# Moving the first sweep's additions, row statistics and normalisations behind other slabs, in smaller pieces

### What does this kernel compute?

```python
h = maximum(layernorm(x), 0)
x = x + h @ W_self.T + (adj @ h) @ W_neigh.T + b
h = maximum(layernorm(x), 0)
h = relu(adj @ (h @ W1) + b1)
h = relu(adj @ (h @ W2) + b2)
x = x + h
```

### What was edited?

In the first pair of blocks the statistics of chunk 1's rows stand behind slabs 3 to 8 instead of 4 to 11, the square root and the reciprocal come three slabs earlier, and the normalisation is cut into five pieces behind slabs 11 to 15 instead of two pieces of four rows-of-128 behind 14 and 15. In the third chunk the work on chunk 1's output moves from slabs 9 to 21 to slabs 17 to 23. In the later chunks the addition `first_output` moves from slab 7 to 9, the statistics from one piece behind slab 8 to two behind 10 and 11, and the rest two or so slabs later. In the last 16 slabs of chunk 7 `first_output` comes one slab earlier, the statistics are cut in three, and the normalisation comes one slab later. No instruction is added or taken out; only places and the order between slabs differ.

```diff
--- before.py
+++ after.py
@@ -106,6 +106,9 @@
     return 2 * CHUNKS if c == 0 else CHUNKS if c == 2 else 2 if c < 2 * CHUNKS else 1
 
 
+LATE_STATS = {7: range(0, 3), 9: range(3, 6), 10: range(6, SLABS)}
+
+
 HALF_CHUNK = range(SLABS // 2), range(SLABS // 2, SLABS)
 
 
@@ -136,6 +139,9 @@
 STATS_AT = {1: 0, 2: 1, 3: 2, 5: 3, 6: 4, 7: 5, 9: 6, 10: 7}
 NORM_AT = {5: 0, 6: 1, 8: 2, 9: 3, 10: 4, 11: 5, 12: 6, 13: 7}
 PAIR = 2 * SLABS
+
+SECOND_STATS = {3: range(0, 1), 5: range(1, 3), 6: range(3, 5), 7: range(5, 7), 8: range(7, SLABS)}
+SECOND_NORM = {11: range(0, 2), 12: range(2, 4), 13: range(4, 6), 14: range(6, 7), 15: range(7, SLABS)}
 
 
 def g_count(sweep, j, kind):
@@ -471,10 +477,10 @@
                     if b == 0:
                         if u == 1:
                             norm_x(1, 0, HALF_CHUNK[1])
-                        if u == 13:
+                        if u == 10:
                             deviation(2, range(SLABS))
-                        if u >= 14:
-                            norm_x(2, 1, HALF_CHUNK[u - 14])
+                        if u in SECOND_NORM:
+                            norm_x(2, 1, SECOND_NORM[u])
                     elif b + 1 < CHUNKS:
                         if u == 1:
                             deviation(ln_unit(b + 1), range(SLABS))
@@ -494,25 +500,25 @@
                             deviation(ln1_unit(0), range(SLABS))
                         if 7 <= slab <= 14:
                             norm_x1(0, range(slab - 7, slab - 6))
-                        if slab == 16:
+                        if slab == 21:
                             deviation(ln1_unit(1), range(SLABS))
-                        if 18 <= slab <= 21:
-                            norm_x1(1, range(2 * slab - 36, 2 * slab - 34))
+                        if 22 <= slab <= 23:
+                            norm_x1(1, HALF_CHUNK[slab - 22])
                     else:
                         if slab == 5:
                             save_side(c - 1)
-                        if slab == 10:
+                        if slab == 13:
                             deviation(ln1_unit(c - 1), range(SLABS))
-                        if 12 <= slab <= 15:
-                            norm_x1(c - 1, range(2 * slab - 24, 2 * slab - 22))
+                        if 14 <= slab <= 15:
+                            norm_x1(c - 1, HALF_CHUNK[slab - 14])
                     if c == CHUNKS - 1:
                         late = slab - late_slab
                         if late == 3:
                             save_sum(c)
-                        if late == 9:
+                        if late == 11:
                             deviation(ln1_unit(c), range(SLABS))
-                        if 11 <= late <= 14:
-                            norm_x1(c, range(2 * late - 22, 2 * late - 20))
+                        if 12 <= late <= 15:
+                            norm_x1(c, range(2 * late - 24, 2 * late - 22))
                 else:
                     if slab == 5 and not ends_with_extra(c - 1):
                         save_side(c - 1)
@@ -655,14 +661,14 @@
                     if b == 0:
                         if u == 0:
                             row_shift(1, HALF_CHUNK[1])
-                        if 4 <= u <= 11:
-                            x_stats(1, range(u - 4, u - 3))
-                        if u == 11:
+                        if u in SECOND_STATS:
+                            x_stats(1, SECOND_STATS[u])
+                        if u == 8:
                             variance(2, range(SLABS))
-                        if u == 13:
+                        if u == 10:
                             row_shift(2, range(SLABS))
-                        if u >= 12:
-                            x_stats(2, range(2 * u - 24, 2 * u - 22))
+                        if 11 <= u <= 14:
+                            x_stats(2, range(2 * u - 22, 2 * u - 20))
                         if u == 15:
                             variance(3, range(SLABS))
                     else:
@@ -687,39 +693,42 @@
                             variance(ln1_unit(0), range(SLABS))
                         if slab == 6:
                             row_shift(ln1_unit(0), range(SLABS))
-                        if slab == 9:
+                        if slab == 17:
                             first_output(1)
-                        if slab == 10:
+                        if slab == 18:
                             x1_stats(1, HALF_CHUNK[0])
-                        if slab == 11:
+                        if slab == 19:
                             x1_stats(1, HALF_CHUNK[1])
                             variance(ln1_unit(1), range(SLABS))
-                        if slab == 17:
+                        if slab == 21:
                             row_shift(ln1_unit(1), range(SLABS))
-                        if slab == 19:
+                        if slab == 22:
                             base_plus_x(2)
-                        if slab == 21:
+                        if slab == 23:
                             add_base_bias(2)
                     else:
-                        if slab == 7:
+                        if slab == 9:
                             first_output(c - 1)
-                        if slab == 8:
-                            x1_stats(c - 1, range(SLABS))
+                        if slab == 10:
+                            x1_stats(c - 1, HALF_CHUNK[0])
+                        if slab == 11:
+                            x1_stats(c - 1, HALF_CHUNK[1])
                             variance(ln1_unit(c - 1), range(SLABS))
-                        if slab == 11:
+                        if slab == 13:
                             row_shift(ln1_unit(c - 1), range(SLABS))
-                        if slab == 12:
+                        if slab == 14:
                             base_plus_x(c)
-                        if slab == 14:
+                        if slab == 15:
                             add_base_bias(c)
                     if c == CHUNKS - 1:
                         late = slab - late_slab
-                        if late == 7:
+                        if late == 6:
                             first_output(c)
-                        if late == 8:
-                            x1_stats(c, range(SLABS))
+                        if late in LATE_STATS:
+                            x1_stats(c, LATE_STATS[late])
+                        if late == 10:
                             variance(ln1_unit(c), range(SLABS))
-                        if late == 10:
+                        if late == 11:
                             row_shift(ln1_unit(c), range(SLABS))
                 elif c > CHUNKS:
                     if slab == 2 and not ends_with_extra(c - 1):
```

### Where does the old version spend its time?

The page is one execution under the profiler, slowest core; times in us unless marked ns, Lnnn a source line. Parts: engine busy times, 40 slices in busy tenths (PEclk is TensorE's granted clock), DMA queues, the critical chain, the costliest instruction groups (busy, mean ns, idle before and its releaser), DMA issues.

```text
span 2194.1 us, 27224 instructions
## 1 busy us (share of the span) xinstructions
PE 2164.1 (99%) x9792; PEld 1792.2 (82%) x9792; DVE 1663.3 (76%) x1744; ACT 1418.0 (65%) x1552; POOL 18.4 (1%) x40
## 2 busy tenths in 40 slices
PE   7999999999999999999999999999999999999999
PEld 5888788888888888888788888888888888888887
DVE  7998888686776765765878686777787777777798
ACT  7988776675665654655767575666665666556575
POOL 0000000000000000000000000000000000000000
PEclk9999999999999999999999999999999999999999
DMA  9999787677666665665877676767676767778795
GB/s 356 365 352 341 286 309 288 242 300 272 242 249 234 233 230 191 251 254 201 309 268 286 246 284 245 273 259 269 249 293 258 269 245 291 268 275 307 293 354 204
DMA packets 84834, 600.32 MB, mean 274 GB/s; under 512 B 9424, under 2 KB 9424, under 8 KB 13584
## 3 DMA queue, kind: packets, MB, share of 16 engines
q1 hardware_dynamic: 80064, 579.90, 71.2%
q0 software_dynamic: 4688, 19.34, 2.4%
HBM read 590.81 MB, written 8.39 MB: 273 GB/s over the span
## 4 chain that ended last, share of the span: by engine, by line
PE 92%; DVE 5%; ACT 2%; issue 1%; DMA 1%; SPq 0%; DVEq 0%; ACTq 0%
PE lead_acc L822 50%; PE side_acc L822 26%; PE work_ps L822 13%; DVE a_rest L596 2%; PE work_ps L770 2%; ACT a_high L439 1%; DMA a_ring<-in_adj_t 1%; DVE g_rest L600 1%; DVE stats L539 1%; PE side_acc L770 1%; ACT h_all L401 0%; DVE x_buf L589 0%; PE work_ps L763 0%; DVE mean_var L548 0%; DVE o_buf L632 0%
## 5 line engine op out<-in xcount | busy, mean ns | idle before, releaser
L596 DVE TENSOR_TENSOR a_rest<-a_ring,a_high 128x1024 fp32r<-128x1024 f32 x1104 | 1325.3, 1222 | 507.8 <-ACT a_high L439 497.9
L439 ACT ACTIVATE a_high<-a_ring 128x1024 fp32r<-128x1024 f32 x1104 | 1159.8, 1057 | 713.6 <-PE side_acc L822 590.2
L822 PE MATMUL lead_acc<-a_high,g_high 128*128 128x512 f32 x1760 | 548.2, 393 | 22.1 <-DVE g_rest L600 20.1
L822 PE MATMUL lead_acc<-a_rest,g_high 128*128 128x512 f32 x1760 | 542.7, 390 | 0.0
L822 PE MATMUL lead_acc<-a_high,g_rest 128*128 128x512 f32 x1760 | 542.4, 389 | 0.0
L822 PEld LDWEIGHTS lead_acc<-a_high,g_high 128*128 128x128 f32 x1760 | 326.5, 188 | 94.4 <-issue 20.6
L822 PEld LDWEIGHTS lead_acc<-a_rest,g_high 128*128 128x128 f32 x1760 | 330.7, 188 | 69.3
L822 PEld LDWEIGHTS lead_acc<-a_high,g_rest 128*128 128x128 f32 x1760 | 330.7, 188 | 69.2
L822 PE MATMUL side_acc<-a_high,g_high 128*128 128x512 f32 x880 | 271.8, 390 | 2.7 <-DVE a_rest L596 1.7
L822 PE MATMUL side_acc<-a_rest,g_high 128*128 128x512 f32 x880 | 271.1, 389 | 0.0
L822 PE MATMUL side_acc<-a_high,g_rest 128*128 128x512 f32 x880 | 271.0, 389 | 0.0
(11 more groups left out here) (48 smaller groups left out, 445.4 us busy)
## 6 DMA issues: line engine op xcount, KB each, us to landing
a_ring<-in_adj_t SPq DMA_DIRECT2D x552, 1024.0 KB, 4.9
x_rows<-x_buf POOLq DMA_DIRECT2D x8, 512.0 KB, 5.2
h_all<-in_adj_t POOLq DMA_DIRECT2D x4, 1024.0 KB, 5.9
part<-in_x_rows POOLq DMA_DIRECT2D x7, 512.0 KB, 7.7
out_rows<-o_buf POOLq DMA_DIRECT2D x7, 512.0 KB, 3.5
h_all<-x_rows POOLq DMA_DIRECT2D x6, 512.0 KB, 3.7
part<-in_x_rows SPq DMA_DIRECT2D x2, 256.0 KB, 2.9
out_rows<-o_buf SPq DMA_DIRECT2D x2, 256.0 KB, 2.0
```

Source lines behind the costliest of these rows:

```text
L439: nc.scalar.activation(a_high[:, u % DEPTH], slab_of(blk, u), ACT.Copy).then_inc(high_ready, 1)
L596: rest = nc.vector.tensor_tensor(a_rest[:, u % DEPTH], slab_of(blk, u), a_high[:, u % DEPTH].bitcast(F32), ALU.subtract)
L822: mm = nc.tensor.matmul(acc[:, cols(half)], w[:, g, u], a[:, u % DEPTH, cols(half)], start=opens and u == 0 and (w, a) == (g_high, a_high) ...
```

### What were the times without the change?

| what | before |
|---|---|
| time, median of 3 runs (lowest to highest) | 2197.14 us (2196.52 to 2198.57) |
| the profiled execution: its time, its span | 2195.87 us, 2194.1 us |
| PE (TensorE) busy | 2164.1 us, 99% |
| DVE (VectorE) busy | 1663.3 us, 76% |
| ACT (ScalarE) busy | 1418.0 us, 65% |
| granted TensorE clock | 1.00 in every stretch asked for |

### Faster or slower?

The kernel now needs 0.52% less time.

| what | before | after |
|---|---|---|
| time, median (lowest to highest) | 2197.12 us (2196.52 to 2198.57, 4 runs) | 2185.78 us (2185.61 to 2186.44, 4 runs) |
| ratio, 95% interval | | 0.9948 (0.9937 to 0.9960) |
| the profiled execution: its time, its span | 2195.87 us, 2194.1 us | 2185.91 us, 2184.1 us |
| PE busy; idle (span less busy) | 2164.1 us; 30.0 us | 2161.3 us; 22.8 us |

The change makes the kernel 11.3 us faster, 0.52%. In the profiled executions it is 10.0 us, of which 7.2 us are idle time of TensorE and 2.8 us are time that the profile counts as busy, although the instructions are the same. The profiled execution of before was itself 1.25 us under the median of its kernel.

The account below looks back on a forecast made before the run. TensorE was taken as the bound, busy 2164.1 of 2194.1 us, with 10.9 us idle to win. Third chunk 2.0, later chunks 3.2, late slabs 1.3 and first pair 1.0 sum to 7.5 us: 2189.6 us, range 2187.2 to 2192.6 us.

Parts of the forecast that it names:

- the work stood on slabs that feed one accumulator: Cause claimed for VectorE's late remainders: statistics and aggregation hold it 2.3 us there; shared slabs give both engines room.
- idle time taken as the price of a wait: Between 27 and 1100 us: the change can win only TensorE's idle time where the moved work stands, 10.9 us.
- the later chunks: Chunks between the third and the late slabs: some 3.6 us idle, 0.7 us a chunk; 3.2 us counted as won.
- The third chunk: Addition, statistics and normalisation move to shared slabs, where TensorE takes twice as long: 2.0 of 2.2 us won.
- The late slabs: Addition fills VectorE's 1.28 us idle time, statistics are cut; engines stay nearly full: 1.3 of 3.6 us won.
- The first pair: Earlier, split normalisation ends most of 1.6 us idle, doubled statistics cost some back: 1.0 us won.
- The loss that the prediction feared from doubled statistics: First pair: doubled statistics on slabs where VectorE just keeps pace cost back some of the 1.6 us; no separate size.
- The strongest case against: Fast slabs held equally by ScalarE or transfers; waits reappear, some 3 us won, 2194 us; within 0.2% given 0.12.

### Why was the prediction wrong in size, and right in place?

The forecast was 2189.6 us (range 2187.2 to 2192.6 us); measured were 2185.78 us against 2197.12 us, 11.3 us won where 7.5 us were forecast. The direction held, and so did the place of the gain; the price put on a wait didn't.

**The main cause.** In chunks 3 to 7 of the first sweep the addition and the row statistics stood behind slabs 7 and 8, so that VectorE was late with slabs 8 and 9. The change puts them behind slabs 9 to 11. From slab 8 on slabs are shared by two accumulators, TensorE works 2.7 us on each and VectorE forms a remainder in some 1.1 us, so VectorE gains a lead that the moved work then uses up. Both waits in each chunk disappear. With this part alone the kernel took 2190.74 us against 2197.13 us, 6.4 of the 11.3 us, and each of the five chunks became 1.28 to 1.31 us shorter. ScalarE's part of this work moved too and was not tried alone; before, ScalarE sat idle for 2.66 us there, waiting for the aggregation on VectorE, so it didn't hold the chunk up.

The prediction said that the work stood on slabs that feed one accumulator and would move to shared ones. In these chunks that is true of the addition alone. The statistics stood behind slab 8, the first shared one, and cost a wait there, because VectorE reached it without a lead.

**The step that failed: idle time taken as the price of a wait.** The prediction said that the change "can win only what TensorE idles where that work stands", 10.9 us in all, and gave the later chunks 3.2 of 3.6 us. They won 6.47 us. A wait costs its idle time and about 0.3 us besides, which the profile counts as busy. Of that, 0.16 us is the overlap of neighbouring matmul pairs that a wait takes away (records of 0.61 us, starts 0.45 us apart), and some 0.1 us a slower first pair behind it. The first row of six matmuls behind a wait took 1.65 us where 1.36 us is usual. With the statistics cut in two at their old places, one wait of 0.27 us went from each chunk and 0.57 us came back. For waits as short as 0.27 and 0.46 us this adds three quarters to the price: 0.46 + 0.27 + 2 x 0.28 = 1.29 us a chunk instead of 0.73 us. The total of 11.3 us is above the 10.9 us that the prediction took as the limit. Counting closes the sum nearly: between 27 and 1100 us the listed waits of TensorE went from 18 to 6 and the idle time from 10.9 to 3.3 us, and 7.6 + 12 x 0.28 = 11.0 us. The busy time of PE fell by 2.8 us with the same instructions, although the profile of after has three more slow pairs at its start. Why the first pair behind a wait is slower is open; the granted clock reads 1.00 there.

**The third chunk: right, a little low.** 2.0 us were forecast from moving its work on chunk 1's output to shared slabs, 2.25 us came. Before there were three waits there, 0.39 + 0.26 + 1.52 = 2.17 us of idle time; after there is one of 0.55 us. With 0.28 us more for each wait, 3.01 us less 0.83 us is 2.2 us. The one that is left is new: it stands ahead of the first shared slab, for a `g_rest` of 1.22 us, where before TensorE was held up by only 0.16 us.

**The late slabs: mechanism as forecast, 1.3 us forecast, 1.7 us won.** The addition does fill VectorE's idle time. In the timeline of VectorE after, it follows the remainders directly, and the statistics stand in three pieces between them:

```profile
1026.20 2.35 DVE L602 TENSOR_TENSOR a_rest<-a_ring,a_high 128x1024 fp32r<-128x1024 f32 x2
1028.47 1.22 DVE L595 TENSOR_TENSOR x_buf<-work_ps,h_all 128x1024 f32<-128x1024 f32 x1
1029.84 1.23 DVE L602 TENSOR_TENSOR a_rest<-a_ring,a_high 128x1024 fp32r<-128x1024 f32 x1 [0.15 <-ACT a_high L445]
1030.98 0.67 DVE L545 BATCH_NORM_STATS2 stats<-x_buf 128x6 f32<-128x128 f32 x3
```

VectorE had idled 1.28 us ahead of that remainder before, and idles 0.15 us now. Before there were waits of 1.69, 0.94 and 0.18 us, after there are waits of 0.25, 0.39 and 0.74 us. The last one grew, by 0.56 us: it stands ahead of the first slab behind these 16, and its cause was not tested. Of the 1.7 us, 1.45 us are idle time by the windows. The 3.6 us that the prediction read for these slabs also held a wait of 0.66 us at 1083 us, outside them, which is 0.62 us after. This part was not run alone, so how much the earlier addition and how much the cuts brought is open.

**The first pair: 1.0 us forecast, about 1.2 us won.** With the statistics and the normalisation of the first pair moved and split, the wait of 1.44 us became 0.61 us and a second one of 0.14 us went; 0.83 + 0.14 us of idle time and 0.28 us for the wait that went are 1.25 us. Whether the statistics or the normalisation did it is open. With this part alone the kernel took 2195.53 us against 2197.13 us, with an interval (0.9983 to 1.0002) that just includes no change; the trace has 25.44 us instead of 26.64 us between the first two products with `w_self`. The loss that the prediction feared from doubled statistics is not seen apart from this sum. Read at face value the two profiles would say that nothing was won here, since six slow pairs of matmuls stood at the start of the kernel after and three at that of before.

**The strongest case against, waits that reappear behind the moved work, came only in small.** In chunks 3 to 7 no wait of TensorE is left: the stretch from 280 to 1000 us is busy without a gap. The 0.55 us in the third chunk and the 0.56 us behind the late slabs are such waits. Both are still ended by VectorE's `g_rest`, and not by ScalarE or a transfer.

**The sum.** 6.47 + 2.25 + 1.71 + 1.2 us is 11.6 us, less 0.24 us lost again after 1134 us, 11.4 us; the medians differ by 11.3 us. The 0.24 us are not the change's doing as far as the traces tell: from the last weights product of the first sweep at 1134.84 or 1124.60 us to the end it took 1059.3 us before, 1059.5 us after and up to 1060.1 us in the four other runs' traces, and the six differ in TensorE's idle time between 1590 and 1660 us (0.30 us before, 0.45 us after, up to 0.93 us).

**Cutting was not what won in chunks 3 to 7.** With the statistics in one piece behind slab 11 each of the five chunks took exactly as long as with two pieces (for example 121.48 us, before 122.77 us), and the kernel 2189.81 us. Cut at the old places they won 2.83 us, less than half.

### What carries over to other kernels?

Put side work of a helper engine where the helper has a lead over the bottleneck engine, which is some steps into a stretch on which the bottleneck engine works long, and not at its first step. Where there is no such stretch, cut the work small. When pricing a wait of TensorE, add its restart to the idle time (here about 0.3 us for each wait), so count the waits and don't only sum their idle time; milestones at the same instruction in two traces show the full price. And compare how two profiled executions started before reading a difference of a microsecond near the start.

### What was not expected of the hardware?

- A wait of TensorE that shows 0.27 us of idle time costs 0.57 us, one that shows 0.46 us some 0.7 us. The rest lies in time that the profile counts as busy.
- The first matmuls run at half the later pace, pairs 0.85 us apart against 0.45 us, and when that ends differs between executions: after three pairs in the profile of before, after five or six in the other five traces. From the first matmul to the first product with `w_self` it took 17.43 us before and 18.58 us after, 1.15 us more. The granted clock in the profile's windows reads 1.00 throughout, from 13 us on, so it doesn't show this. The Trainium skill ("TensorE: Matmul & The Clock Gate", "Wait — 56ns, not 53.3ns?") states that matmuls of 512 columns start 426.7 ns apart with the array at 1.2 GHz and 215.7 ns apart at 2.4 GHz. An estimate from these figures is 0.853 us for a slow pair, and the trace agrees with 0.85 us; for a fast one it is 0.43 us, and the trace has 0.45 us, with weight loads between the matmuls. That page of the Trainium skill ("What you observe") also states that the moment of the step differs from run to run, and the six traces agree.
- The start varies too: the first matmul came between 12.86 and 13.98 us in the six traces, behind the first tile's transfer. These 1.1 us and the 1.15 us above are some two thirds of the spread between runs of the kernel before (2195.48 to 2198.95 us); that they cause it is not shown.
- Apart from that the first sweep repeats to 0.05 us: the third chunk took 125.23 to 125.28 us in the five traces in which its places are the old ones.
